# One core: the last local attention stage reordered, and its heads mixed by sixteen SBUF-to-SBUF copies

### Which function is being tuned?

```python
# x: (4, 128, 512)  ctx: (4, 2048, 512)  16 heads of 32
x = x + cross_attention(layernorm(x), ctx, ctx)     # softmax over the 128 queries (axis=1)
x = x + local_attention(layernorm(x))               # below
x = x + moe(layernorm(x))                           # 8 experts of 512-1024-512, top 1

def local_attention(hidden):                        # b=4, n=128, halves of 64 tokens
    qkv = hidden @ w_qkv.T + b_qkv
    q, k, v = split(qkv)                            # each (b, h=16, group, 128, 32)
    out1 = attention(q[first 64], k[first 64], v[first 64])
    out2 = attention(q[last 64], k[last 64], v[last 64])
    out = concatenate([out1, out2])                 # (b, group, h, 128, 32): the heads come before the tokens
    return out.transpose(0, 2, 1, 3, 4).reshape(b, n, h * d)
```

### What does the change do?

In the last batch alone, TensorE makes the value projection behind the four score products and VectorE takes it between the second and the third score copy; both engines get an order list. In every batch, the write to DRAM and the read back are replaced by sixteen copies from `o2` to `mixed`, one for each head, all issued on SyncE's queue without a wait between them. Each takes 32 columns of 128 partitions (128 pieces of 128 bytes, 16 KB) and writes 8 partitions of 512 columns.

```diff
@@ -35,7 +35,6 @@
     es = ExitStack()
     with es:
 
-        heads_d = nc.dram_tensor("local_heads", (NB, H, L, DH), F32, kind="Internal").ap()
         slots_x = nc.dram_tensor("slots_x", (STEPS * P, D), F32, kind="Internal").ap()
         slots_y = nc.dram_tensor("slots_y", (STEPS * P, D), F32, kind="Internal").ap()
 
@@ -194,8 +193,8 @@
             "attn_ready", "wo_done", "x1n_ready", "tr_done", "tr_ready"))
         qkv2_done, qkv2_ready, s2_done, s2_read, s2_ready, p2_exp = (sem(n) for n in (
             "qkv2_done", "qkv2_ready", "s2_done", "s2_read", "s2_ready", "p2_exp"))
-        pt_done, pt_ready, o2_done, o2_read, heads_out, heads_in = (sem(n) for n in (
-            "pt_done", "pt_ready", "o2_done", "o2_read", "heads_out", "heads_in"))
+        pt_done, pt_ready, o2_done, o2_read, heads_in = (sem(n) for n in (
+            "pt_done", "pt_ready", "o2_done", "o2_read", "heads_in"))
         lg_done, lg_taken, lg_ready = sem("lg_done"), sem("lg_taken"), sem("lg_ready")
         oh_ready, pref_done, plan_ready, xf_ready, scattered = (sem(n) for n in (
             "oh_ready", "pref_done", "plan_ready", "xf_ready", "scattered"))
@@ -233,6 +232,12 @@
         AT_NORM = {2: 1, 8: 2, 14: 3}
         AT_BIAS = 20
 
+        order = list(range(2 * AFTER))
+        LAST_PE = [p for p in order if p != AT_V]
+        LAST_PE.insert(LAST_PE.index(AT_S + G - 1) + 1, AT_V)
+        LAST_DVE = [p for p in order if p != AT_V]
+        LAST_DVE.insert(LAST_DVE.index(AT_S + 1) + 1, AT_V)
+
 
         @block.sync
         def _(sp):
@@ -263,11 +268,10 @@
             def local_heads(n):
 
                 sp.wait_ge(o2_read, n + 1)
-                sp.dma_start(heads_d[n].rearrange("h t d -> t h d"),
-                             o2[:, :].rearrange("t (h d) -> t h d", d=DH)).then_inc(heads_out, 16)
-                sp.wait_ge(heads_out, n * 16 + 16)
-                sp.dma_start(mixed[:, :], heads_d[n].rearrange("h t d -> (h t d)").rearrange("(p c) -> p c", c=D)
-                             ).then_inc(heads_in, 16)
+                for h in range(H):
+                    rows = P // H
+                    sp.dma_start(mixed[rows * h:rows * (h + 1), :],
+                                 o2[:, DH * h:DH * (h + 1)]).then_inc(heads_in, 16)
 
             load_ctx(0, 0)
             sp.dma_start(bq_col[:, :], bq).then_inc(consts_in, 16)
@@ -739,14 +743,14 @@
                 if place == AT_O:
                     dve.wait_ge(ot_done, n + 1)
 
-                    wait(dve, heads_out, n * 16)
+                    wait(dve, heads_in, n * 16 * H)
 
                     nc.vector.tensor_tensor(o2[:, :].rearrange("p (h d) -> p h d", d=DH),
                                             ps_m[:, :].rearrange("p (h d) -> p h d", d=DH),
                                             rz2[:, :].unsqueeze(2).to_broadcast([P, H, DH]), ALU.mult
                                             ).then_inc(o2_read, 1)
                 if place == AT_X2_IN:
-                    dve.wait_ge(heads_in, n * 16 + 16)
+                    dve.wait_ge(heads_in, (n + 1) * 16 * H)
                     link(nc.vector.tensor_tensor(row, row, mixed[:, :], ALU.add))
                     norm(row, 2 * n + NB + 1, x1n_ready)
                     nc.vector.tensor_scalar(x_sb[:, n, :], row, 1.0, None, ALU.mult)
@@ -846,7 +850,7 @@
                 link(nc.vector.tensor_tensor(oh_idx[:, idle, :], oh[:, idle, :], counts[:, idle, :], ALU.mult))
                 link(nc.vector.tensor_reduce(rank[:, idle], oh_idx[:, idle, :], AX, ALU.add))
 
-            for place in range(2 * AFTER):
+            for place in LAST_DVE:
                 if place == AT_X2_IN:
                     route_first()
                 local(NB - 1, place)
@@ -1091,7 +1095,7 @@
 
                         pe.wait_ge(s2_read, n * G + g)
                     if g == 0:
-                        pe.wait_ge(qkv2_ready, 3 * n + 3)
+                        pe.wait_ge(qkv2_ready, 3 * n + (2 if last_batch else 3))
                     mm(in_bank(g).rearrange("p g l -> p (g l)"), q2t[:, g, :], kd[:, g, :], start=True, stop=True
                        ).then_inc(s2_done, 1)
 
@@ -1107,6 +1111,8 @@
                 def weigh_local(g):
 
                     pe.wait_ge(pt_ready, n * G + g + 1)
+                    if g == 0:
+                        pe.wait_ge(qkv2_ready, 3 * n + 3)
                     for k in range(G):
                         h = G * g + k
                         last = mm(in_bank(g)[DH * k:DH * (k + 1), 0, :], v2[:, h * DH:(h + 1) * DH],
@@ -1177,7 +1183,7 @@
                     last = count(ones, n, n + 1, NB + 1)
                 last.then_inc(pref_done, 1)
 
-            for place in range(2 * AFTER):
+            for place in LAST_PE:
                 if place == AT_X2_IN:
                     route_first()
                 local(NB - 1, place)
```

### What does the profiler show before the change?

The page is one execution under the profiler, slowest core; times in us unless marked ns, Lnnn a source line. Parts: engine busy times, 40 slices in busy tenths (PEclk is TensorE's granted clock), DMA queues, the critical chain, the costliest instruction groups (busy, mean ns, idle before and its releaser), DMA issues. The chain is left out here.

```text
span 929.0 us, 19021 instructions
## 1 busy us (share of the span) xinstructions
PE 827.7 (89%) x6656; PEld 689.3 (74%) x6656; DVE 534.6 (58%) x1097; ACT 408.4 (44%) x2102; POOL 181.9 (20%) x143
## 2 busy tenths in 40 slices
PE   5999999899999988999998899999967635999992
PEld 5789888788889877878887788889854325777671
DVE  7866755865776648557755765776742651122221
ACT  1555757554577555547665554577570100000000
POOL 7122243221212212211222221222210001000001
PEclk9999999999999989999998999999986856999997
DMA  7685324322232322222334322232328117999703
GB/s 253 156 272 156 107 72 112 92 69 47 69 92 70 94 71 69 69 69 70 91 81 106 91 64 53 69 92 70 70 46 332 53 23 267 330 341 341 281 24 102
DMA packets 109651, 114.61 MB, mean 123 GB/s; under 512 B 16624, under 2 KB 82160, under 8 KB 109552
## 3 DMA queue, kind: packets, MB, share of 16 engines
q1 hardware_dynamic: 107952, 108.09, 39.0%
q0 software_dynamic: 1600, 5.24, 1.6%
HBM read 70.58 MB, written 9.18 MB: 86 GB/s over the span
## 5 line engine op out<-in xcount | busy, mean ns | idle before, releaser
L480 ACT ACTIVATE e_sb<-ps_s,nmax 128x128 f32<-128x128 f32 x1024 | 358.4, 401 | 259.5 <-DVE nmax L640 259.5
L480 ACT ACTIVATION_READ_ACCUMULATOR e_sb<-ps_s,nmax 128x1 f32 x1024 | 247.2, 241 | 0.0
L640 DVE TENSOR_REDUCE nmax<-ps_s 128x4 f32<-128x512 f32 x256 | 160.3, 682 | 30.2 <-PE ps_s L1030 29.5
L397 POOL TENSOR_TENSOR v_scaled<-v_raw,rz 128x512 f32<-128x512 f32 x64 | 68.7, 1074 | 510.8 <-DVE rz L645 339.8
L997 PE MATMUL ps_proj<-ctx_hi,wk_hi 128*128 128x256 f32 x512 | 148.3, 290 | 2.9 <-POOL ctx_lo L388 2.9
L997 PE MATMUL ps_proj<-ctx_lo,wk_hi 128*128 128x256 f32 x512 | 145.8, 285 | 0.0
L997 PE MATMUL ps_proj<-ctx_hi,wk_lo 128*128 128x256 f32 x512 | 145.6, 284 | 0.0
L1026 PE MATMUL ps_s<-qd_hi,kt_lo 128*128 128x512 f32 x256 | 115.2, 450 | 19.3 <-DVE qd_both L607 12.8
L1030 PEld LDWEIGHTS ps_s<-qd_both,k_pair 128*128 128x128 f32 x512 | 103.1, 201 | 14.3 <-issue 1.4
L1030 PE MATMUL ps_s<-qd_both,k_pair 128*128 128x256 f32 x512 | 107.7, 294 | 0.0
L1011 PE MATMUL ps_proj<-wv_hi,ctx_hi 128*128 128x512 f32 x256 | 105.0, 410 | 0.0
(11 more groups left out here) (153 smaller groups left out, 972.1 us busy)
## 6 DMA issues: line engine op xcount, KB each, us to landing
w<-in_w SPq DMA_DIRECT2D x18, 2048.0 KB, 9.4
k_pair<-kt_hi SPq DMA_DIRECT2D x256, 128.0 KB, 2.4
ctx_raw<-in_ctx_t SPq DMA_DIRECT2D x32, 512.0 KB, 3.3
wqkv<-in_wqkv_t SPq DMA_DIRECT2D x1, 3072.0 KB, 17.2
slots_x<-s SPq DMA_DIRECT2D x11, 256.0 KB, 4.2
b<-in_b SPq DMA_DIRECT2D x9, 256.0 KB, 11.2
xs<-slots_x SPq DMA_DIRECT2D x9, 256.0 KB, 8.8
slots_y<-y POOLq DMA_DIRECT2D x9, 256.0 KB, 7.1
```

The lines of the kernel that those rows point to most:

```text
L397: nc.gpsimd.tensor_tensor(out=v_scaled[:, t % 2, :].rearrange("p (h d) -> p h d", d=DH), in0=v_raw[:, t % 4, :].rearrange("p (h d) -> p h ...
L480: last = nc.scalar.activation(e_sb[:, t % 2, h * L:(h + 1) * L], ps_s[g][:, k, :], ACT.Exp, bias=nmax[:, t % 2, h:h + 1], scale=1.0, accum ...
L640: nc.vector.tensor_reduce(nmax[:, t % 2, G * g:G * (g + 1)], ps_s[g][:, :, :], AX, ALU.max, negate=True).then_inc(max_done, 1)
```

### How fast was the old version?

| what | us |
|---|---|
| measured time, median of 3 (lowest, highest) | 932.71 (931.66, 932.80) |
| span of the profiled execution | 929.0 |
| TensorE busy in the span | 827.7 (89%) |
| VectorE busy in the span | 534.6 (58%) |
| last batch: output projection starts, second normalised row is transposed | 699.36, 756.75 |
| first expert's first product starts, last expert's last product ends | 777.77, 912.07 |
| granted TensorE clock in 717 to 724, 724 to 730, 730 to 742 (share of full) | 1.00, 0.72, 0.86 |
| loop, batch 2: VectorE writes the normalised row (L556), start and duration | 668.87, 0.49 |

### What was expected?

The prediction took the chain of waits to bound the last batch's local stage and TensorE the loop. Its sum was 932.7 - 1.0 + 4.9 + 3.1 = 939.7 us, with a range of 934 to 945.

### What happened to the run time?

Slower: a run takes 1.8% more time than it did.

The changed kernel takes 949.82 us (median of 4, 941.88 to 951.47), the kernel before 932.45 us beside it (median of 4). The ratio is 1.018, with a 95% interval of 1.0139 to 1.022: 17 us slower, where 7 us were forecast. The fastest of its four executions had a mean granted TensorE clock of 0.942, as the kernel before in its profiled one; the other three, 949.48 to 951.47 us, had 0.931 to 0.933. The profiled execution has a span of 947.8 us, against 929.0 before.

The account below looks back on a forecast made before the run.

Parts of the forecast that it names:

- the reordering: Last batch's local stage: value projection behind the scores starts the third score copy near 734.1 instead of 735.14; gain 1.0 us.
- The last stage's copies: Last batch's mixing: sixteen copies leaving one queue in turn take 10.6 us instead of 5.7; loss 4.9 us.
- the landing: Mixing of the heads: the last copy lands 2.66 us after the fifteen issues counted before it.
- The issue's price: SyncE's queue: 0.53 us an issue, between 0.41 and 0.65; fifteen take 7.95 us.
- The loop's step: Three loop batches: mixed heads complete near 667.7, normalised row at 671.8; about 1.0 us waiting each, loss 3.1 us.
- TensorE's slack: Loop: normalised row ready at 669.36 before the change, TensorE transposed it at 670.74; later readiness makes TensorE wait.
- the next key pairs: SyncE's queue in the loop: issued later behind the copies, but still landing ahead of their scores; no loss counted.

### Why the prediction had the right direction and less than half of the size

The forecast was 939.7 us, 7 us slower: a gain of 1.0 from the reordering, a loss of 4.9 from the copies in the last stage and of 3.1 from those in the loop. Measured were 949.8 us, 17 us slower and beyond the range of 934 to 945.

The main cause is that sixteen copies issued one after another on one queue deliver the mixed heads about 12 us after they are written, where the way through DRAM took under 6. It acts in the last stage, where nothing hides it, and in each of the three stages in the loop, where VectorE and then TensorE wait for the heads. With the copies in the loop alone the kernel was 10.0 us slower (942.53 against 932.55 us); with them in the last stage alone it took 935.98 us, 6.9 more than without any (929.04).

- The reordering was taken to bring the third score copy 1.0 us forward. That held: it began 9.56 us after the keys instead of 10.56, in the changed kernel and in one with the reordering alone, whose heads all went through DRAM as before. That kernel was 2.65 us faster (929.04 against 931.69 us; ratio 0.9971, 0.9955 to 0.9988); the trace locates 1.0 us of it in that step.
- The last stage's copies were priced by 0.53 us for an issue, between 0.41 (the write of the heads to DRAM) and 0.65 (the key pairs, which SyncE copies for coming scores), and 2.66 us for the landing. The issue's price is the term that failed. The right row was the key pairs': it too copies between SBUF partitions, and the heads' copies took 0.65 us each (0.61 and a gap of 0.04), 1.8 us more over fifteen issues. The landing took 2.01, and this 0.65 us in the other direction hid part of the error by luck. From the written heads to the row's addition the stage took 6.3 us more than before (12.07 against 5.81) instead of 4.9. That this is issuing and not moving is shown by halving the row of issues: with the last batch's sixteen copies as eight on each of two queues, heads to addition took 8.27 us and not 12.12, and the kernel was 3.2 us faster (932.79 against 935.98 us).
- The loop's step had the right mechanism, and two of its terms failed. The first is the same price. The forecast let the row's addition start 10.6 us after the first issue and found 1.0 us of waiting for TensorE in each batch; the copies took 12.1 (663.65 to 675.73 in the third batch), and 13.3 in the first, where the sixteen issues took 11.89 us. TensorE's slack was found rightly, so the extra went straight into its wait for the normalised row: 3.62, 2.39 and 2.40 us, 8.4 in all, and not 3.1.
- The second is TensorE's clock, whose loss the sum left out for the loop, so it stood there at nothing. After a wait of 2.40 and one of 0.69 us in the third batch, the granted clock fell to 0.50 of full, which is 1.2 GHz, and the scores ran at 0.63 us a record instead of 0.40. With three products whose result is overwritten put into the wait, the clock stayed at 1.00, 2.4 GHz, and the stretch from that batch's heads to the third record of weighed values behind them took 26.95 us instead of 29.75, where the kernel before took 24.31. So the clock cost 2.8 us there, as much again as the late heads (2.6). In the first two batches the kernel before had already idled for 3 us at the turn of the loop and run at half clock behind that (0.50 in 328 to 332 and 502 to 506 us), and the batches lost little beyond the new wait (3.8 and 2.8 us against 3.62 and 2.39 of waiting). The Trainium skill, on the page "TensorE: Matmul & The Clock Gate", section "What's actually happening", says that a monitor of the array's recent activity sets the gate; by that rule a wait can cost more than its length, and the run with products in the wait agrees. Not every execution pays the same: the changed kernel's fastest, 941.88 us, had a mean granted clock of 0.942, the other three, near 950 us, 0.931 to 0.933, and with the copies in the loop alone two executions near 940 us had 0.940 and 0.942, two near 945 us 0.934. What decides between them is not shown.
- That the next key pairs would still land in time held in the changed kernel, with help from TensorE's wait for the row: the last of them landed near 680.3 us in the third batch, and the scores began at 683.05. Without its wait TensorE would have begun them near 679.8, an estimate from the 3.27 us between weighing and scores before (669.73 to 673.00) added to 676.50. With the heads on time, by the way through DRAM, and sixteen further copies queued around it, TensorE waited 1.98 us for key pairs in the third batch and the kernel was 3.9 us slower (936.02 against 932.11 us); with all sixteen behind the way through DRAM, which put the key pairs 3.2 us later still, it waited 4 to 6 us in each batch and lost 12.5 (945.07 against 932.55 us). Behind the wait for the heads stood a second limit.

The parts (-2.65, +6.9 and +10.0 us) add up to 14.3 us, the changed kernel's interval is +13.0 to +20.5; whether the remaining 3 us are more than spread stays open. Medians of four depend here on how many executions kept the higher clock: one of four in the changed kernel, two of four with the copies in the loop alone.

### What carries over to other kernels?

Price a transfer that is cut into pieces by the number of issues on one queue, and take the price from a row with the same kind of source and target, not from the cheapest transfer of the trace. Where a queue's wait is moved into a loop, look at everything behind it in order: who waits for the transfer, what else is queued behind the issues, and whether TensorE's wait is long enough to lower its clock, since the clock can cost as much again as the wait.

### What did the runs show of the hardware?

A copy of 16 KB between partitions occupied SyncE's queue for 0.61 us and a gap of 0.04, a copy of 128 KB between partitions (a key pair) for 0.62, and a write of 256 KB in 2,048 pieces to DRAM for 0.41 us: in these rows an issue's time doesn't follow the bytes or the number of pieces. Two queues issuing at once took 0.70 and 0.84 us for each copy, so the second queue brought 3.85 us in the stage (12.12 to 8.27) and not the 5.2 that eight issues less should bring. The Trainium skill, page "DMA: Bandwidth & Descriptors", section "Issuing engines are not separate DMA queues", says that issuing from several engines saves only the time of initiating, which is usually small beside the transfer; here, with sixteen small copies, that time was 10.6 of 12.1 us, so it was the larger part, and the measurement decides.

A wait of 2.40 us on a TensorE that had run at full clock and, one short product group later, another of 0.69 us was followed by a lowered clock (0.75 in 679 to 683 us, 0.50 in 683 to 687, 0.90 in 687 to 691); at two levels, 1.00 and 0.50, that makes 6.8 us at half clock, an estimate from these three shares. The wait of 0.69 us alone, in the kernel before, left the clock at 1.00.
